# The last batch's routing chain and its scatters moved to earlier tiles of the expert loop

## The chip, the cores and the metric

The kernel runs on one core of one Trainium2 chip. The metric is the device time of one execution in microseconds (us); the kernel before takes 310.88 us, the median of 3 runs (310.45 to 312.26). Everything below that has a line number (L1319) refers to the code of the kernel before.

## The reference, cut to what matters

The input is x, 4 batches of 1024 tokens with 128 features. Two residual steps are computed:

```python
x = x + attention(layernorm(x))            # scores = (h*w_lhs) @ (h*w_rhs)^T, softmax, @ h; per batch
x = x + experts(layernorm(x))              # 8 experts, 128 -> 512 -> 128
# experts:
probs = softmax(xf @ router_w.T);  top 2 of 8, gates normalised to sum 1
h     = gelu_tanh(xf @ w_fc[e] + b_fc[e])
out   = h @ w_proj[e] + b_proj[e]
y     = sum over the two chosen experts of gate * out
```

The kernel computes only the two chosen experts of each token. So each token's normalised row is written ("scattered") to two places of a table in DRAM, sorted by expert, and expert tiles are read from there.

## The kernel before, in words

**Tiles.** There are 32 token tiles of 128 tokens, 8 for each of the B = 4 batches; a half batch of 4 tiles is a "unit" u (batch 3 holds units 6 and 7). The attention of the four batches runs first. Then comes the loop over 47 expert tiles (`NTILES`): 24 wide ones of 256 rows and 23 narrow ones of 128, in the sequence `ORDER`: the first 16 are wide, from k = 16 on one wide tile alternates with three narrow ones. Position k of the loop is a "step"; each engine has its own function `step(k, a)`, called by `run_each_tile`, and goes through its instructions in the order written. Only semaphores tie the engines together.

**TensorE, step k** (L1323): turn the rows of tile k+2 (`turn_slots`, L1276), up projection of tile k (`up`, L1289), down projection of tile k-2 (`down`, L1303). Tile 0's up comes before the loop. `down(k)` waits for the bias addition of tile k-2 (L1314), because two tiles share the PSUM buffer `av_ps`. At the end of step 4 stands `rank_round` for the last round, behind a wait for the second bias addition; it puts the ranks of batch 3's tokens within their experts into the second half of one `av_ps` bank (`rank_at`, L257). `down(3)`, in step 5, waits until VectorE has taken the ranks out (`ranks_kept`, L1311).

**VectorE, step k** (L1787): pieces of side work, then `keep_rows(k)` (five small operations on the rows of tile k: gates and result row numbers), `add_bias(k-3)` (L1772) and `gate(k-3)`. `add_bias(k-3)` waits for the up projection of tile k. The side work is:
- for batch 3: `take_stats2(7)` and `take_moments2(7)` (norm statistics of unit 7), the 12 operations of `picks` (choice of the two experts, `choose`), `find_gap`, `keep_ranks`, `find_slots` (slot numbers and gates written to `stage`), and `split_h2` for units 6 and 7 (the low half of the normalised rows);
- the tables that say which expert each tile has and where its rows start: `second_table` (tiles 8 to 15), `late_table` (16 to 23) and `small_table` (24 to 46), each some 28 small dependent operations handed out in pieces by `steps(table, n)`.

At the head of each table's first tile every engine that needs it loads the expert numbers from it into a register (`load_experts`), VectorE before its step 0.

**ScalarE, step k** (L1035): copy of the turned rows of tile k+2, gelu of tile k (four activations), and the normalised rows of batch 3 (`make_h2(u, t)`; then `high_h2(u)`), one tile t for each step. `make_h2(7, ...)` waits for `split_h2(6)` of VectorE, as both units use one buffer `h2`.

**GpSimd** (L867 to L899): first the 16 scatters of batch 2 (`dispatch(2, i)`, an indirect DMA of 128 rows each), with `scale_ln2(6)`, `scale_ln2(7)` (the inverse deviation and the shift of the norm) and `gate_powers` between them. Then, in step k, `give_back(k-4)`: one or two indirect DMAs that write the gated results of a tile; it waits for the up projection of tile k. In steps 6 and 7 stand the 16 scatters of batch 3 as two lumps of eight (`LAST_SCATTERS`). `dispatch(3, i)` waits for `split_h2` of its unit and for `meta_made`, the last operation of `find_slots`.

**SyncE** (L646 to L664): `load(k)` brings the rows of tile k from DRAM, eight tiles ahead of their use. Ahead of tile 8 it waits for the second table and for all scatters of batches 0 and 2; ahead of tile 16 for the third table and for all scatters of batches 1 and 3. From tile 8 on, `load(k)` waits for `keep_rows(k-7)`.

`find_gap` reads the inverse deviation of both units, so it waits for the second operation of `scale_ln2(7)` (L1556):

```python
dve.wait_ge(ln2_rstd, ROUNDS[r][1] // TU)
```

Of the kernel before, what the change touches and what calls it, by code (L numbers as in the profile page):

```python
# [23 lines left out]
def preln_attention_moe(nc, x, w_lhs, w_rhs, router_wT, w_fc, b_fc, w_proj, b_proj, out):  # L24
# [12 lines left out]
    B = 4  # L37
# [47 lines left out]
    with ExitStack() as ctx:  # L85
# [594 lines left out]
        def _(pool):  # L680
# [94 lines left out]
            def dispatch(b, i):  # L775

                t, k = divmod(i, K)
                n = b * BT + t
                pool.wait_ge(h2lo_made, n // TU + 1)
                pool.wait_ge(meta_made, next(r for r, (_, stop) in enumerate(ROUNDS) if n < stop) + 1)  # L780
                if n == 0:
                    pool.wait_ge(emptied, 32)
                pool.indirect_dma_start(out=slots[:, :], out_offset=bass.IndirectOffsetOnAxis(ap=slot[:, n, k:k + 1], axis=0),  # L783
                                        in_=stage[:, b % 2, t, :], in_offset=None).then_inc(dispatched[b % 2], 16)
# [85 lines left out]
            for i in range(5, 11):  # L870
                dispatch(B - 2, i)
            scale_ln2(2 * B - 1)
            for i in range(11, 15):
                dispatch(B - 2, i)
            gate_powers(len(ROUNDS) - 1)
            for i in range(15, SCATTERS):
                dispatch(B - 2, i)


            LAST_SCATTERS = {6: range(0, 8), 7: range(8, SCATTERS)}  # L880

            def give_back(k, a):

# [18 lines left out]
        def _(act):  # L902
# [35 lines left out]
            def make_h2(u, t):  # L938
                act.wait_ge(ln2_shift, u + 1)
                b = u // 2  # L940
                n = token_tile(u, t)
                if u >= 1:
                    act.wait_ge(h2lo_made, u)
                scale = rstd2[:, b % 2, (u % 2) * TU + t:(u % 2) * TU + t + 1]
                bias = shift2[:, u % 2, t:t + 1]
                act.activation(h2[:, t, :], res[:, n, :], ACT.Identity, bias=bias, scale=scale).then_inc(h2_made, 1)

            def high_h2(u):

                act.wait_ge(h2_made, TU * (u + 1))  # L950
                b = u // 2
                if b >= 2:
                    act.wait_ge(dispatched[b % 2], 16 * K * BT * (b // 2))
                high = stage[:, b % 2, (u % 2) * TU:(u % 2 + 1) * TU, :].bitcast(F16)[:, :, 0:D]
                act.activation(high, h2[:, :, :], ACT.Copy).then_inc(h2hi_made, 1)
# [79 lines left out]
            def step(k, a):  # L1035
                if tile_there(k + 2):
                    copy_xT(k + 2, (a + 2) % NB)
                if tile_there(k):
                    gelu(k, a)

                if k < 2:
                    make_h2(2 * B - 2, 2 + k)
                    if k == 1:
                        high_h2(2 * B - 2)
                if 2 <= k < 6:
                    make_h2(2 * B - 1, k - 2)
                    if k == 5:
                        high_h2(2 * B - 1)
            act.activation(gelu_ready[:, :], scale_down[:, 0:1], ACT.Gelu_apprx_tanh)
            act.wait_ge(table_made, 1)  # L1050
# [7 lines left out]
        def _(pe):  # L1058
# [244 lines left out]
            def down(k, a):  # L1303
                e = expert.pop(k)
                pe.wait_ge(gelu_done, k + 1)
                if k == 0:

                    pe.wait_ge(res_made, 2 * B)
                    pe.wait_ge(lgpart_made, 2 * B)
                if k == 3:  # L1310
                    pe.wait_ge(ranks_kept, len(ROUNDS))  # L1311
                if k >= 2:
                    pe.wait_ge(biased_made, k - 1)

                for h in range(halves_of(k)):
                    rows = slice(h * P, (h + 1) * P)
                    o = av_ps[:, a % 2, h * D:(h + 1) * D]
                    for c in range(HC):
                        mm = pe.matmul(o, hid[:, a % NH, c, rows], wpr[:, e, c, :], start=(c == 0 and h == 0), stop=(c == HC - 1), skip_group_check=True)  # L1319
                if k >= LATE:  # L1320
                    mm.then_inc(late_down, 1)

            def step(k, a):  # L1323
                if tile_there(k + 2):
                    turn_slots(k + 2, (a + 2) % NB)
                if 0 < k < NTILES:
                    up(k, a)
                if k >= 2:
                    down(k - 2, (a - 2) % NB)
                if k == 4:  # L1330

                    pe.wait_ge(biased_made, 2)
                    rank_round(len(ROUNDS) - 1)


# [16 lines left out]
        def _(dve):  # L1352
# [122 lines left out]
            def take_stats2(u):  # L1475
                dve.wait_ge(res_made, u + 1)
                for t in range(TU):
                    ins = dve.bn_stats(stats2[:, u % 2, t, :], res[:, token_tile(u, t), :])
                ins.then_inc(ln2_stats, 1)

            def take_moments2(u):
                dve.wait_ge(ln2_stats, u + 1)
                if u >= 2:
                    dve.wait_ge(ln2_mean, u - 1)
                for t in range(TU):
                    ins = dve.bn_aggr(moments2[:, u % 2, t, :], stats2[:, u % 2, t, :])
                ins.then_inc(ln2_moments, 1)
                dve.wait_ge(ln2_moments, u + 1)
                if u >= 2:
                    dve.wait_ge(ln2_rstd, u - 1)  # L1490
                dve.tensor_scalar(var2[:, u % 2, :], moments2[:, u % 2, :, 1], EPS, None, ALU.add).then_inc(ln2_var, 1)
# [24 lines left out]
            def picks(r):  # L1516

                mine = within(r)
                n = mine.stop - mine.start
                logits = lg[:, mine, :]  # L1520
                dve.wait_ge(lg_made, ROUNDS[r][1] // TU)
                if r >= 1:
                    dve.wait_ge(ranked, r)
                for k in range(K):
                    p, top, number = pick[k][:, mine, :], best[:, mine, k], first_id[k][:, mine]
                    route_settle()
                    route_link(dve.tensor_reduce(top, logits, AX_X, ALU.max))
                    yield
                    route_settle()
                    route_link(dve.tensor_tensor(p, logits, bc(top, n), ALU.is_equal))  # L1530
                    yield
                    route_settle()
                    route_link(dve.scalar_tensor_tensor(out=p, in0=p, scalar=-2.0 * E, in1=expert_id[:, mine, :],
                                                        op0=ALU.mult, op1=ALU.add))
                    yield
                    route_settle()
                    route_link(dve.tensor_reduce(number, p, AX_X, ALU.min))
                    yield
                    route_settle()
                    route_link(dve.tensor_tensor(p, p, bc(number, n), ALU.is_equal))  # L1540
                    yield
                    if k == 0:
                        route_settle()
                        route_link(dve.scalar_tensor_tensor(out=logits, in0=p, scalar=-3e38, in1=logits, op0=ALU.mult, op1=ALU.add))
                        yield
                route_settle()
                first, second = (pick[k][:, mine, :].rearrange("p (a t) e -> p a t e", t=TU) for k in range(K))
                dve.tensor_tensor(taken[:, halves(r), 0:TU, :], first, second, ALU.add).then_inc(taken_made, 1)
# [196 lines left out]
            small_table = make_table(dve, note, settle, 3)  # L1745
            last = len(ROUNDS) - 1
            choose = picks(last)

            digits = {}

# [35 lines left out]

            def step(k, a):  # L1787

                if k == 0:
                    take_stats2(2 * B - 1)  # L1790
                    take_moments2(2 * B - 1)
                if 1 <= k < 4:
                    steps(choose, (5, 5, 3)[k - 1])
                if k == 3:
                    find_gap(last)
                    split_h2(2 * B - 2)
                if k < 5:
                    steps(second_table, (3, 4, 4, 2, 20)[k])
                if k == 5:
                    keep_ranks(last)  # L1800
                    find_slots(last)
                if k == 7:
                    split_h2(2 * B - 1)
                if 6 <= k < 10:
                    steps(late_table, (5, 8, 8, 20)[k - 6])
                if 10 <= k < 14:
                    steps(small_table, (8, 8, 8, 20)[k - 10])
                if tile_there(k):
                    keep_rows(k, a)
                if k >= 3:  # L1810
                    add_bias(k - 3, (a - 3) % NB)
                    gate(k - 3, (a - 3) % NB)
# [48 lines left out]
```

## Time and profile before

| | |
|---|---|
| median of 3 runs | 310.88 us (310.45 to 312.26) |
| the profiled execution, first to last instruction | 352.5 us |
| its mean granted TensorE clock | 0.928 of full speed |
| busy: TensorE matmuls / VectorE / ScalarE / GpSimd | 281.2 / 230.5 / 197.3 / 178.5 us |
| attention of the four batches ends at about | 165.5 us |
| last matmul ends at about | 328.7 us |

The profile is of one execution. For it no other time is given than its span, 352.5 us; that is 41.6 us above the median of the runs. Times "at 180.0" are us from the start of that span. In its rows PE is the matmul side of TensorE, PEld its weight loads, DVE VectorE, ACT ScalarE, POOL GpSimd and SPq SyncE's queue. A number in brackets is time in which the engine sat idle just before, with what released it; "issue" and "remote" stand for a wait whose end the profile can't name.

### The profile page before, as it was taken

How to read it: one execution, taken by the hardware profiler on the slowest of the kernel's cores; microseconds unless marked ns; L12 is line 12 of the kernel's file. 1: busy time of each engine (PE TensorE's matmuls, PEld its weight loads, DVE VectorE, ACT ScalarE, POOL GpSimd, SP SyncE). 2: the span in 40 equal slices, each digit the busy share in tenths (PEclk: the TensorE clock that was granted, in tenths of full speed). 3: DMA queues.
4: the chain of work that ended last, by engine and by line, in shares of the span. 5: the costliest groups of instructions: out<-in, count | busy, mean ns of one | idle time of the engine just before them, and what ended most of it. 6: DMA issues, size and time to landing. Idle time of an engine off the chain costs nothing.

```text
span 352.5 us, 8201 instructions
## 1 busy us (share of the span) xinstructions
PE 281.2 (80%) x2223; PEld 247.1 (70%) x2223; DVE 230.5 (65%) x972; ACT 197.3 (56%) x427; POOL 178.5 (51%) x243
## 2 busy tenths in 40 slices
PE   7999999999949987799496353999969999978200
PEld 3689997989748975689486233999959989977200
DVE  4898988889636896887775224685545555634265
ACT  3363778873648634365694213577658888855100
POOL 8030260285757358585777575455554555444500
PEclk9999999999979999999999685899999999989855
DMA  6930000012110001014213221113222222210199
GB/s 214 420 145 0 3 0 3 0 38 87 55 40 32 2 23 48 31 48 126 68 48 108 70 71 53 47 40 94 74 73 80 70 62 79 65 37 32 37 376 338
DMA packets 15450, 28.51 MB, mean 81 GB/s; under 512 B 3904, under 2 KB 9920, under 8 KB 15152
## 3 DMA queue, kind: packets, MB, share of 16 engines
q1 hardware_dynamic: 10800, 17.93, 15.4%
q0 software_dynamic: 4608, 10.07, 8.6%
q8 instruction: 20, 0.33, 0.4%
q14 instruction: 22, 0.18, 0.2%
HBM read 15.83 MB, written 12.16 MB: 79 GB/s over the span
## 4 chain that ended last, share of the span: by engine, by line
PE 65%; DVE 12%; issue 10%; another core or an unknown queue 4%; ACT 3%; POOL 2%; DMA 2%; POOLq 0%; ACTq 0%; DVEq 0%; SPq 0%
PE av_ps L1319 19%; PE av_ps L1114 14%; PE sc_ps L1300 5%; PE sc_ps L1298 5%; PE sc_ps L1299 4%; DVE neg_piece L1435 4%; PE bank L1285 3%; PE sc_ps L1103 2%; DVE res L1823 2%; PE bank L1090 1%; PE bank L1099 1%; DVE res L1821 1%; PE bank L1092 1%; PE bank L1091 1%
## 5 line engine op out<-in xcount | busy, mean ns | idle before, releaser
L887 POOL DMA_INDIRECT results<-prob,result_row x71 | 68.2, 961 | 62.3 <-PE sc_ps L1300 26.6
L1319 PE MATMUL av_ps<-raw_proj,raw_fc 128*128 x568 | 78.1, 287 | 19.1 <-issue 16.0
L1319 PEld LDWEIGHTS av_ps<-raw_proj,raw_fc 128*128 128x128 f32 x568 | 70.9, 199 | 22.1 <-issue 21.7
L1031 ACT ACTIVATE raw_fc<-sc_ps,bfc,scale_down 128x256 f32<-128x256 f32 (+1 forms) x188 | 80.7, 516 | 3.7 <-remote 3.5
L783 POOL DMA_INDIRECT slots<-stage,slot x64 | 62.6, 978 | 30.4 <-issue 20.2
L1114 PE MATMUL av_ps<-h_all,prob 128*128 128x137 f32 x512 | 74.3, 288 | 0.1
L1114 PEld LDWEIGHTS av_ps<-h_all,prob 128*128 128x128 f32 x512 | 67.7, 192 | 4.2 <-DVE res L1463 1.4
L1777 DVE TENSOR_TENSOR h_all<-av_ps,bpr 128x256 f32<-128x256 f32 (+1 forms) x47 | 16.9, 360 | 63.5 <-remote 35.0
L1023 ACT ACTIVATE h_all<-bank 128x512 f16<-128x512 f16 (+1 forms) x47 | 23.0, 493 | 58.9 <-remote 36.1
L1298 PE MATMUL sc_ps<-h_all,wfc_hi 128*128 128x256 f16 (+1 forms) x188 | 44.2, 252 | 4.2 <-issue 2.9
L1300 PE MATMUL sc_ps<-h_all,wfc_lo 128*128 128x256 f16 (+1 forms) x188 | 44.1, 252 | 2.8 <-issue 2.8
L1299 PE MATMUL sc_ps<-h_all,wfc_hi 128*128 128x256 f16 (+1 forms) x188 | 44.3, 252 | 0.5 <-issue 0.5
L1435 DVE TENSOR_REDUCE neg_piece<-bank 128x1 f32<-128x512 f32 x32 | 22.0, 688 | 14.3 <-remote 6.4
L936 ACT ACTIVATE prob<-sc_ps 128x512 f32<-128x512 f32 x32 | 18.1, 599 | 11.5 <-PE sc_ps L1103 10.3
L1435 DVE TENSOR_REDUCE neg_piece<-sc_ps 128x1 f32<-128x512 f32 x32 | 21.9, 685 | 2.6 <-remote 1.4
L1298 PEld LDWEIGHTS sc_ps<-h_all,wfc_hi 128*128 x188 | 18.8, 100 | 6.8 <-issue 5.1
L926 ACT ACTIVATE again<-bank 128x512 f32<-128x512 f32 x16 | 9.6, 597 | 22.0 <-DVE neg_piece L1435 21.7
L1784 DVE TENSOR_SCALAR prob<-h_all,row_gate 128x128 f32<-128x128 f32 x71 | 20.0, 352 | 1.8 <-DVE h_all L1777 0.2
L1299 PEld LDWEIGHTS sc_ps<-h_all,wfc_hi 128*128 x188 | 18.8, 100 | 3.0 <-issue 2.0
L1300 PEld LDWEIGHTS sc_ps<-h_all,wfc_lo 128*128 x188 | 18.7, 100 | 2.6 <-issue 1.2
L1285 PE MATMUL bank<-ident,slots_in 128*128 128x128 f16 x142 | 16.1, 224 | 4.9 <-issue 4.9
L1090 PE MATMUL bank<-hT_hi,q_hi 128*128 128x512 f32 x32 | 14.6, 457 | 3.7 <-DVE next_slot L1570 2.1
(184 smaller groups left out, 516.7 us busy)
## 6 DMA issues: line engine op xcount, KB each, us to landing
slots_in<-slots SPq DMA_DIRECT2D x24, 132.0 KB
raw_fc<-in_w_fc_dram SPq DMA_DIRECT2D x1, 2048.0 KB, 11.3
raw_proj<-in_w_proj_dram SPq DMA_DIRECT2D x1, 2048.0 KB, 15.7
raw_fc<-results SPq DMA_DIRECT2D x4, 512.0 KB, 5.1
raw_proj<-results SPq DMA_DIRECT2D x4, 512.0 KB, 8.0
out_dram<-res SPq DMA_DIRECT2D x8, 256.0 KB, 6.1
res<-in_x_dram SPq DMA_DIRECT2D x3, 512.0 KB, 5.9
slots_in<-slots SPq DMA_DIRECT2D x23, 66.0 KB
```

What stands on the lines that cost most here:

```text
L783: pool.indirect_dma_start(out=slots[:, :], out_offset=bass.IndirectOffsetOnAxis(ap=slot[:, n, k:k + 1], axis=0), in_=stage[:, b % 2, t, :] ...
L887: pool.indirect_dma_start(out=results[:, :], out_offset=bass.IndirectOffsetOnAxis(ap=result_row[a][:, h:h + 1], axis=0), in_=gated[a][h], ...
L1023: act.activation(xT[:, a % NH, 0:n], bank[a % 2][:, :].bitcast(F16)[:, 0:n], ACT.Copy).then_inc(xT_made, 1)
L1031: ins = act.activation(hid[:, a % NH, c, 0:halves_of(k) * P], up_ps(k, c), ACT.Gelu_apprx_tanh, bias=bfc[:, e, c:c + 1], scale=scale_down[ ...
L1114: mm = pe.matmul(att[:, t, 0:AUG], probT[:, m % RING, t * P:(t + 1) * P], h_aug[:, b % 2, exp_rows(n), :], start=(n % BT == 0 and t % 2 == ...
L1285: mm = pe.transpose(o[:, part * w + h * P:part * w + (h + 1) * P], x, ident16[:, :])
L1298: pe.matmul(o, wfc_hi[:, e, of], xT[:, a % NH, 0:w], start=True, stop=False, skip_group_check=True)
L1299: pe.matmul(o, wfc_hi[:, e, of], xT[:, a % NH, w:2 * w], start=False, stop=False, skip_group_check=True)
L1300: mm = pe.matmul(o, wfc_lo[:, e, of], xT[:, a % NH, 0:w], start=False, stop=True, skip_group_check=True)
L1319: mm = pe.matmul(o, hid[:, a % NH, c, rows], wpr[:, e, c, :], start=(c == 0 and h == 0), stop=(c == HC - 1), skip_group_check=True)
L1435: dve.tensor_reduce(neg_piece[:, r // TU, r % TU, c:c + 1], block_bank(n), AX_X, ALU.max, negate=True).then_inc(max_made, 1)
L1784: ins = dve.tensor_scalar(gated[k % NR][h], biased[:, a % NH, h, :], row_gate[:, a, h:h + 1], None, ALU.mult)
```

## The change

The choice of experts of batch 3, with the norm statistics and `find_gap`, moves on VectorE out of steps 0 to 3 to a place ahead of step 0. `rank_round` moves on TensorE from the end of step 4 to the end of step 2 without its wait, and the wait for `ranks_kept` from `down(3)` to `down(1)`. `keep_ranks` moves from VectorE's step 5 to 3, `find_slots` from 5 to 4, `split_h2(6)` from 3 to 2, `split_h2(7)` from 7 to 5. On ScalarE the rest of unit 6's normalised rows are made in step 0, unit 7's two for each step in steps 2 and 3. On GpSimd `gate_powers` goes ahead of four scatters of batch 2, and the two lumps of scatters move from steps 6 and 7 to steps 4 and 6. Nothing is added or left out.

```diff
--- before.py
+++ after.py
@@ -870,14 +870,12 @@
             for i in range(5, 11):
                 dispatch(B - 2, i)
             scale_ln2(2 * B - 1)
-            for i in range(11, 15):
+            gate_powers(len(ROUNDS) - 1)
+            for i in range(11, SCATTERS):
                 dispatch(B - 2, i)
-            gate_powers(len(ROUNDS) - 1)
-            for i in range(15, SCATTERS):
-                dispatch(B - 2, i)
-
-
-            LAST_SCATTERS = {6: range(0, 8), 7: range(8, SCATTERS)}
+
+
+            LAST_SCATTERS = {4: range(0, 8), 6: range(8, SCATTERS)}
 
             def give_back(k, a):
 
@@ -1038,13 +1036,14 @@
                 if tile_there(k):
                     gelu(k, a)
 
-                if k < 2:
-                    make_h2(2 * B - 2, 2 + k)
-                    if k == 1:
-                        high_h2(2 * B - 2)
-                if 2 <= k < 6:
-                    make_h2(2 * B - 1, k - 2)
-                    if k == 5:
+                if k == 0:
+                    make_h2(2 * B - 2, 2)
+                    make_h2(2 * B - 2, 3)
+                    high_h2(2 * B - 2)
+                if 2 <= k < 4:
+                    make_h2(2 * B - 1, 2 * k - 4)
+                    make_h2(2 * B - 1, 2 * k - 3)
+                    if k == 3:
                         high_h2(2 * B - 1)
             act.activation(gelu_ready[:, :], scale_down[:, 0:1], ACT.Gelu_apprx_tanh)
             act.wait_ge(table_made, 1)
@@ -1307,7 +1306,7 @@
 
                     pe.wait_ge(res_made, 2 * B)
                     pe.wait_ge(lgpart_made, 2 * B)
-                if k == 3:
+                if k == 1:
                     pe.wait_ge(ranks_kept, len(ROUNDS))
                 if k >= 2:
                     pe.wait_ge(biased_made, k - 1)
@@ -1327,9 +1326,8 @@
                     up(k, a)
                 if k >= 2:
                     down(k - 2, (a - 2) % NB)
-                if k == 4:
-
-                    pe.wait_ge(biased_made, 2)
+                if k == 2:
+
                     rank_round(len(ROUNDS) - 1)
 
 
@@ -1745,6 +1743,10 @@
             small_table = make_table(dve, note, settle, 3)
             last = len(ROUNDS) - 1
             choose = picks(last)
+            take_stats2(2 * B - 1)
+            take_moments2(2 * B - 1)
+            steps(choose, 13)
+            find_gap(last)
 
             digits = {}
 
@@ -1786,20 +1788,15 @@
 
             def step(k, a):
 
-                if k == 0:
-                    take_stats2(2 * B - 1)
-                    take_moments2(2 * B - 1)
-                if 1 <= k < 4:
-                    steps(choose, (5, 5, 3)[k - 1])
+                if k == 2:
+                    split_h2(2 * B - 2)
                 if k == 3:
-                    find_gap(last)
-                    split_h2(2 * B - 2)
+                    keep_ranks(last)
+                if k == 4:
+                    find_slots(last)
                 if k < 5:
                     steps(second_table, (3, 4, 4, 2, 20)[k])
                 if k == 5:
-                    keep_ranks(last)
-                    find_slots(last)
-                if k == 7:
                     split_h2(2 * B - 1)
                 if 6 <= k < 10:
                     steps(late_table, (5, 8, 8, 20)[k - 6])
```

## Rows read from the trace of the kernel before

**Rows 1.** The page: busy time of TensorE, share of the span, instructions.
```profile
PE 281.2 (80%) x2223; PEld 247.1 (70%) x2223; DVE 230.5 (65%) x972; ACT 197.3 (56%) x427; POOL 178.5 (51%) x243
```

**Rows 2.** Busy by stretch: stretch, length, busy and instructions of five engines, clock, DMA.
```profile
190.60:200.30 9.70, 1.77 (x9) 0.93 (x8) 0.23 (x2) 0.00 (x0) 5.74 (x6) 0.78 0.26 77
...
205.40:218.00 12.60, 2.58 (x12) 1.52 (x10) 3.19 (x16) 2.42 (x5) 7.97 (x9) 0.67 0.23 70
```

**Rows 3.** The same view, one wide tile in the steady part.
```profile
223.84:227.16 3.32, 3.32 (x34) 3.19 (x34) 2.71 (x15) 2.42 (x5) 1.92 (x2) 1.00 0.14 43
```

**Rows 4.** Timeline, VectorE, attention's end to step 5: start, us, operation, idle before.
```profile
168.00 0.87 DVE L1478 BATCH_NORM_STATS2 stats<-res 128x6 f32<-128x128 f32 x4 [0.75 <-issue]
...
169.40 0.16 DVE L485 TENSOR_TENSOR per_expert<-per_expert,ends 128x8 f32<-128x8 f32 x1
...
173.09 0.23 DVE L1540 TENSOR_TENSOR pick<-pick,first_id 128x64 f32<-128x64 f32 x1 [0.49 <-DVE first_id L1537]
...
174.85 0.22 DVE L1544 SCALAR_TENSOR_TENSOR lg<-pick,lg 128x64 f32<-128x64 f32 x1
...
176.02 0.28 DVE L510 TENSOR_REDUCE sums<-chosen 128x16 f32<-128x128 f32 x1
...
178.80 0.17 DVE L522 TENSOR_TENSOR skipped<-tile_row,tile_last 128x8 f32<-128x8 f32 x1
...
180.00 0.42 DVE L1777 TENSOR_TENSOR h_all<-av_ps,bpr 128x256 f32<-128x256 f32 x1 [0.17 <-issue]
...
182.09 0.17 DVE L554 SCALAR_TENSOR_TENSOR tile_start<-of_expert,tile_last 128x8 int32<-128x8 f32 x1
...
182.98 0.42 DVE L1777 TENSOR_TENSOR h_all<-av_ps,bpr 128x256 f32<-128x256 f32 x1
...
185.24 0.23 DVE L1567 TENSOR_TENSOR rank<-av_ps,next_slot 128x64 f32<-128x64 f32 x1 [1.32 <-PE av_ps L1142]
...
187.38 0.17 DVE L1595 COPY stage<-row_id 128x8 f32<-128x8 f32 x1
```

**Rows 5.** Timeline, TensorE: down projection of tile 1, rank round, down of tile 3.
```profile
177.52 1.95 PE L1319 MATMUL av_ps<-raw_proj,raw_fc 128*128 x16
...
183.46 0.21 PE L1136 MATMUL av_ps<-taken,before 128*128 128x80 f16 x1 [0.65 <-issue]
...
185.86 2.05 PE L1319 MATMUL av_ps<-raw_proj,raw_fc 128*128 x16 [0.34 <-issue]
```

**Rows 6.** Timeline, ScalarE: copy of the turned rows of tile 3.
```profile
173.33 0.60 ACT L1023 ACTIVATE h_all<-bank 128x512 f16<-128x512 f16 x1 [3.26 <-remote]
```

**Rows 7.** Timeline, GpSimd: deviation of unit 7, gate powers, scatters.
```profile
172.10 1.05 POOL L745 TENSOR_TENSOR rstd<-var,minus_half 128x4 f32<-128x4 f32 x1
...
178.86 1.67 POOL L792 TENSOR_TENSOR gate<-euler,gap 128x8 f32<-128x8 f32 x1
...
180.73 1.03 POOL L783 DMA_INDIRECT slots<-stage,slot  x1 [0.20 <-issue]
...
188.34 0.96 POOL L783 DMA_INDIRECT slots<-stage,slot  x1 [0.32 <-issue]
...
197.17 0.96 POOL L783 DMA_INDIRECT slots<-stage,slot  x1 [0.31 <-issue]
```

**Rows 8.** SyncE's waits between 180 and 190: us, times, longest.
```profile
SPq L654 <- DMA slots<-stage,slot: 1.4, 1, 1.4
```

**Rows 9.** DMA busy tenths, 40 slices from 220 to 226; timeline, SyncE: load of tile 16.
```profile
DMA  5700000009100000017785100000000000000570
...
221.74 0.33 SPq L662 DMA_DIRECT2D slots_in<-slots  x1
```

**Rows 10.** Busy by stretch, as rows 2, two at half clock; timeline, TensorE.
```profile
100.50:107.30 6.80, 4.21 (x14) 3.73 (x15) 3.38 (x15) 5.09 (x11) 3.45 (x5) 0.50 0.07 22
...
312.10:315.50 3.40, 3.40 (x17) 3.34 (x18) 1.75 (x12) 2.81 (x8) 1.92 (x2) 0.50 0.06 19
...
311.96 2.40 PE L1319 MATMUL av_ps<-raw_proj,raw_fc 128*128 x10 [1.85 <-DVE h_all L1777]
```

## The prediction

> **What bounds the kernel now.** I read the page first: TensorE's matmuls fill 80% of the span [rows 1], so the question is where it waits. The busy table by stretch comes next, because the profiled execution is 41.6 us longer than the median and I must know what in it is real. It has holes: from 190.6 to 200.3 TensorE is busy 1.77 us of 9.7, VectorE 0.23 and ScalarE 0, while GpSimd goes on with its scatters; from 205.4 to 218 TensorE is busy 2.58 us of 12.6 [rows 2]. It loses some 18 us in these two alone, and ScalarE sits idle 3.26 us before 173.33 for nothing that the profile can name, in a smaller one [rows 6]. If all of them belonged to the plain runs, these could not be 41.6 us shorter. So I take the holes for a burden of the profiled execution, lay every duration out without them, and carry only the difference over to the median. Without holes the wide tiles are bound by TensorE: one takes 3.32 us, busy from end to end, with VectorE at 2.7 and GpSimd at 1.9 [rows 3]; I split it into 1.5 for turning and up and 1.8 for down. What is left is the passage from attention to step 6, then tile 16, the first whose rows need every scatter of batch 3.
>
> **The passage before.** The timeline of VectorE shows the chain. Logits end at 167.25; then a register load of the expert numbers, 0.75 ("issue"), then work from 168.0 until the first bias addition at 180.0 [rows 4]. Of these 12.0 us, 0.17 are a wait and 1.35 three pauses of 0.45 between operations that otherwise follow within 0.03 (one of the three stands there) and fall in the hole of rows 6, which leaves 10.5 us of work; without the hole the addition is at 178.5. TensorE starts down(1) at 177.52 in the trace [rows 5], which without ScalarE's 3.26 is 174.3; down(2) it reaches at 174.3 + 1.8 + 1.5 = 177.6 and waits for the bias, until 179.0. down(2) ends at 180.8. The second bias addition comes 2.98 later than the first [rows 4], over at 181.9; rank_round waits for it (0.65 in the trace [rows 5]) and runs 0.4. With its turning and up, down(3) starts at 183.9 to 184.1 and isn't held by the ranks, whether I take the 1.32 in front of their removal [rows 4] as real or as a hole; the 0.34 before down(3) [rows 5] goes the same way. TensorE is free for step 6 at 185.9. There it wants the rows of tile 8. The last scatter of batch 2 starts at 180.73 [rows 7]; SyncE waits 1.4 us for it beyond the table at 182.26 [rows 4, 8], to 183.7, so 2.97 us lie between the scatter's start and its release. A load needs 0.75 to be issued, its packets end 1.7 after 221.74, and I add 0.7 for the report, an estimate: of the scatter's 2.97, 1.03 are its own instruction and the rest, 1.94, are packets and report, of which I give the report a third [rows 7, 9]. That makes 3.2 in all. So the rows are there at 186.9, and **step 6 starts at 186.9**.
>
> **The passage after.** Norm statistics now follow at once at 167.25. They take 1.4 (168.0 to 169.4); the twelve choice operations take 2.8, at 0.235 each from the five between 174.85 and 176.02 [rows 4]. find_gap's first operation ends at 171.7, and now it must wait: the inverse deviation comes off GpSimd at 172.10 + 1.05 = 173.15 [rows 7], behind six scatters of batch 2 that nothing moves. That is a new wait of 1.4 us, and everything on VectorE is queued behind it: the register load (0.75, no longer beside anything), the remaining 6.1 us of the 10.5, and keep_ranks, 0.34. Together 173.15 + 7.2 = 180.35 for the first bias addition, 1.85 later than before. In that order keep_ranks stands 1.0 before it (the piece from 178.80 [rows 4]): ranks out at 179.3. Here is the cost: the wait for them sits at down(1), which was free at 174.3, instead of at down(3). So TensorE waits 5 us there. From 179.3 it runs down(1), step 4, step 5: 1.8 + 3.32 + 3.32 = 8.45, to 187.8. Does anything hold it again? Second bias addition: 180.35 + 0.9 + find_slots 1.87 (its last operation ends at 187.55, it begins 0.34 after 185.24) + 2.07 to 185.2, over at 185.6; down(3) is at 186.0, no wait. Table 2: 184.4, plus 3.2 is 187.6 for tile 8's rows: no wait, by 0.2. Batch 2's last scatter: gate_powers 1.67 runs ahead of it instead of behind four others, its start is at 180.4. ScalarE makes two normalised rows in a step where it made one, and waits for split_h2(6) until 177.5 in both orders (178.80 less 1.35 before; 173.15 plus the register load, two steps' side work and itself after). With two such rows at some 0.5, copy and gelu of tile 3 (2.42 together [rows 3]) end near 181, and down(3), which starts at 186, covers them with 5 us. Without the cover each 1 us there would cost 1. So **step 6 starts at 187.8: +0.9**. Bounds: -1.0, if the two idle times of rows 5 just go and nothing takes their place; +1.9, the whole delay of the bias addition.
>
> **Tile 16.** Scatters and give-backs go at 1.26 us each on GpSimd (188.34 to 197.17 for seven [rows 7]), one behind the other. Before: give-back of tile 1 waits for up(5), 184.1, the first lump starts at 187.0, and eight scatters, two give-backs and eight scatters later the last one has started at 187.0 + 17 x 1.26 = 208.4; plus 2.97 and 3.2, rows there at 214.6. TensorE would want them eight wide tiles after step 6, 186.9 + 26.6 = 213.5: a wait of 1.1 us which the trace does not show, as the holes gave GpSimd time. After: the first lump waits only for find_slots, 183.1; then 8 + 4 + 8 items, the last starts at 183.1 + 19 x 1.26 = 207.0, rows there at 213.2. TensorE wants them at 187.8 + 26.6 = 214.4: no wait. The third and fourth tables stay in their steps, and load(17)'s table is due a step before its use, in both. **Sum:** 214.4 against 214.6, -0.2 us; behind that both are the same.
>
> How long a scatter takes to report matters here. The rows give 2.97 from start to release [rows 7, 8]. [...]
>
> **The rivals.** A measurement of this kernel can tell about 0.5%, 1.55 us, from no change; the forecast is inside it.
> [...]
> *Slower, 314.1.* One mechanism: the wait of 5 us at down(1) is in one piece where before it was 1.4, 1.1 and 1.0. From 100.5 on, where TensorE is busy only 4.21 of 6.8 us, the clock was halved for all 6.8 [rows 10]; with TensorE busy throughout that costs 3.4 us: -0.2 + 3.4 = +3.2. It decides from the point where that one wait is long enough for a fall, and step 6 then comes at 191. For it: the length. Against: the move works only if VectorE is as late as I sum. [...]
> *The holes are real.* If scatters slow the other engines in plain runs too, a lump beside the crowded steps 4 and 5 costs more than beside 6 and 7, and lumps apart less than lumps in a row: I can give only 5 us either way, 306 or 316. *It does nothing:* ranks and scatters are hidden anyway, 310.9, which no measurement separates from the forecast.
>
> **How the numbers follow.** Forecast with the do-nothing case 0.45, faster by the clock or by a free passage 0.24, slower by the clock 0.23, holes 0.08, split evenly. So faster 0.28, same 0.45, slower 0.27. The time is 310.88 - 0.2 = 310.7. The forecast's own range is 309.4 to 312.4 (-1.5 to +1.5 by the bounds of the passage and of the report time). For 8 in 10 it must reach both clock cases, 308.4 to 314.2; only the holes' 5 us and the tails of both lie outside.
>
> **What would show it.** In the profile after: VectorE idle before find_gap's second operation by 1 to 1.5 us, released by GpSimd; keep_ranks at about 179 and one TensorE wait ahead of down(1) of 4 to 6 us; no wait before down(3); the first lump right behind the last scatter of batch 2 with 1 to 2 us between; load of tile 16 two steps or more ahead of its use. The granted clock from 179 to 187 decides between forecast and slower. It would be wrong if down(1) starts by 176, if tile 8's rows come late, or if the holes move with the lumps and the median moves with them.

## The result: slower, by the one long wait and the clock behind it

The changed kernel takes 313.12 us (median of 7 runs, 312.29 to 314.21) beside 310.88 us for the kernel before: ratio 1.007, 95% interval 1.0049 to 1.0092. A second series gave 312.91 against 310.09, ratio 1.0088 (1.0063 to 1.0113). The forecast was no change, 310.7. The time lies inside the range of 308.4 to 314.2, near the rival "slower, 314.1".

The profile of the changed kernel has no holes; its span is 310.6 us. So from here on it is compared with a second profile of the kernel before, taken in the experiments, which has none either (span 308.3). In both the turn of tiles 0 and 1 starts at 153.1 to 153.2, in the profile shown ahead of the prediction at 161.7: subtract 8.6 from the times of the prediction to find them here.

TensorE between attention and the turn of tile 16, kernel before, timeline of the clean profile:

```profile
170.87 3.67 PE L1319 MATMUL av_ps<-raw_proj,raw_fc 128*128 x16 [2.58 <-DVE h_all L1777]
174.33 0.25 PE L1136 MATMUL av_ps<-taken,before 128*128 128x80 f16 x1
...
176.16 1.95 PE L1319 MATMUL av_ps<-raw_proj,raw_fc 128*128 x16
178.06 0.40 PE L1285 MATMUL bank<-ident,slots_in 128*128 128x128 f16 x4
...
206.10 0.40 PE L1285 MATMUL bank<-ident,slots_in 128*128 128x128 f16 x4 [1.12 <-DMA slots_in<-slots]
```

The same of the changed kernel (its L1318 is L1319 before, its L1284 is L1285):

```profile
171.58 3.78 PE L1318 MATMUL av_ps<-raw_proj,raw_fc 128*128 x16 [6.28 <-DVE next_slot L1568]
175.15 0.64 PE L1284 MATMUL bank<-ident,slots_in 128*128 128x128 f16 x4
...
182.31 0.39 PE L1284 MATMUL bank<-ident,slots_in 128*128 128x128 f16 x4
...
208.87 0.39 PE L1284 MATMUL bank<-ident,slots_in 128*128 128x128 f16 x4
```

The row with 6.28 is down(1) behind its wait for the ranks. It takes 3.78 us where a down takes 1.95 (the row at 176.16). Tile 8 is turned at 182.31 instead of 178.06, 4.3 us later. Then the wait for the rows of tile 16 is gone: from the turn of tile 8 to that of tile 16 the kernel before takes 28.0 us and the changed one 26.6, the 8 x 3.32 of [rows 3]. The idle times of 0.65 and 0.34 us that [rows 5] show ahead of the rank round and of down(3) are not there in the clean profile (its rows at 174.33 and 176.16 have none).

The busy table by stretch gives the clock: it is the figure behind the five busy times, ahead of DMA share and GB/s. First the kernel before, then the changed one:

```profile
163.00:171.00 8.00, 5.42 (x53) 4.89 (x53) 7.35 (x40) 4.46 (x10) 6.43 (x9) 1.00 0.13 43
171.00:174.40 3.40, 3.40 (x17) 3.34 (x18) 2.80 (x16) 3.40 (x9) 2.90 (x3) 0.50 0.13 41
174.40:179.00 4.60, 4.58 (x51) 4.11 (x50) 3.78 (x23) 3.41 (x8) 3.44 (x4) 1.00 0.37 105
```
```profile
163.00:169.40 6.40, 2.31 (x29) 1.74 (x27) 3.58 (x21) 2.68 (x6) 5.72 (x7) 1.00 0.09 28
169.40:176.20 6.80, 4.62 (x23) 4.39 (x24) 6.14 (x40) 4.56 (x10) 3.36 (x5) 0.50 0.13 42
```

Both kernels fall to half clock (0.50 in the table) in the passage: the one before for 3.4 us behind a wait of 2.58, the changed one for 6.8 us during and behind a wait of 6.28. The fall in the kernel before was hidden from me by the holes: in the disturbed execution TensorE's idle time was spread over six places between 167 and 186, of 0.34 to 1.74 us each, and the clock was full at down(2) and around it (1.00 from 176 to 191).

VectorE of the changed kernel, timeline. It shows the chain of the prediction link by link:

```profile
162.99 0.16 DVE L1552 TENSOR_TENSOR step_down<-best 128x8 f32<-128x8 f32 x1
164.98 0.20 DVE L1557 TENSOR_TENSOR gap<-step_down,rstd 128x8 f32<-128x8 f32 x1 [1.83 <-issue]
165.93 0.17 DVE L485 TENSOR_TENSOR per_expert<-per_expert,ends 128x8 f32<-128x8 f32 x1 [0.74 <-issue]
...
170.93 0.22 DVE L1565 TENSOR_TENSOR rank<-av_ps,next_slot 128x64 f32<-128x64 f32 x1
...
172.28 0.42 DVE L1779 TENSOR_TENSOR h_all<-av_ps,bpr 128x256 f32<-128x256 f32 x1
...
174.80 0.17 DVE L1593 COPY stage<-row_id 128x8 f32<-128x8 f32 x1
...
177.67 0.42 DVE L1779 TENSOR_TENSOR h_all<-av_ps,bpr 128x256 f32<-128x256 f32 x1 [0.78 <-PE sc_ps L1299]
```

And GpSimd of the changed kernel, which ends the first of these waits with the inverse deviation at 163.84 + 1.05, and whose first lump starts after 2.53 us of waiting for find_slots:

```profile
163.84 1.05 POOL L745 TENSOR_TENSOR rstd<-var,minus_half 128x4 f32<-128x4 f32 x1
...
175.75 0.96 POOL L783 DMA_INDIRECT slots<-stage,slot  x1 [2.53 <-DVE stage L1593]
```

### The profile page after: what moved, and what is told of

Its sections match the earlier page's. It is cut to its first block, busy times and chain, and to the rows that moved or that the text cites. A ratio compares the mean times of both kernels' runs of the same rounds, so it can differ in the third digit from the quotient of the medians.

```text
span 310.6 us, 8201 instructions
## 1 busy us (share of the span) xinstructions
PE 269.2 (87%) x2223; PEld 241.7 (78%) x2223; DVE 230.1 (74%) x972; ACT 196.4 (63%) x427; POOL 178.4 (57%) x243
## 4 chain that ended last, share of the span: by engine, by line
PE 59%; issue 11%; POOL 10%; DVE 7%; ACT 5%; DMA 4%; SPq 1%; POOLq 1%; DVEq 0%; ACTq 0%
PE av_ps L1318 21%; PE av_ps L1113 10%; POOL slots L783 7%; PE sc_ps L1297 5%; PE sc_ps L1298 4%; PE sc_ps L1299 4%; DMA raw_proj<-results 3%; DVE neg_piece L1433 3%; PE bank L1284 2%; PE sc_ps L1102 1%; ACT h_all L907 1%; PE bank L1089 1%; PE bank L1091 1%; PE bank L1090 1%; ACT prob L934 1%
## 5 line engine op out<-in xcount | busy, mean ns | idle before, releaser
L1318 PE MATMUL av_ps<-raw_proj,raw_fc 128*128 x568 | 74.2, 282 | 6.3 <-DVE next_slot L1568 6.3
L1318 PEld LDWEIGHTS av_ps<-raw_proj,raw_fc 128*128 128x128 f32 x568 | 68.7, 196 | 7.3 <-issue 7.0
L1113 PE MATMUL av_ps<-h_all,prob 128*128 128x137 f32 x512 | 73.2, 285 | 0.6 <-DVE lg_part L1464 0.5
L1113 PEld LDWEIGHTS av_ps<-h_all,prob 128*128 128x128 f32 x512 | 66.8, 190 | 4.5 <-DVE res L1461 1.7
L1297 PE MATMUL sc_ps<-h_all,wfc_hi 128*128 128x256 f16 (+1 forms) x188 | 43.0, 248 | 1.1 <-ACT raw_fc L1029 1.1
L1298 PE MATMUL sc_ps<-h_all,wfc_hi 128*128 128x256 f16 (+1 forms) x188 | 43.0, 247 | 0.0
L1299 PE MATMUL sc_ps<-h_all,wfc_lo 128*128 128x256 f16 (+1 forms) x188 | 42.9, 247 | 0.0
L1786 DVE TENSOR_SCALAR prob<-h_all,row_gate 128x128 f32<-128x128 f32 x71 | 19.1, 313 | 1.8 <-DVE h_all L1779 0.2
L1297 PEld LDWEIGHTS sc_ps<-h_all,wfc_hi 128*128 x188 | 18.5, 98 | 2.4 <-issue 1.5
L1298 PEld LDWEIGHTS sc_ps<-h_all,wfc_hi 128*128 x188 | 18.4, 98 | 0.9
L944 ACT ACTIVATE h<-res,shift,rstd 128x128 f32<-128x128 f32 x32 | 14.2, 486 | 7.0 <-DVE stage L1496 3.9
```

Of the source, the lines that this page charges most:

```text
L1113: mm = pe.matmul(att[:, t, 0:AUG], probT[:, m % RING, t * P:(t + 1) * P], h_aug[:, b % 2, exp_rows(n), :], start=(n % BT == 0 and t % 2 == ...
L1297: pe.matmul(o, wfc_hi[:, e, of], xT[:, a % NH, 0:w], start=True, stop=False, skip_group_check=True)
L1298: pe.matmul(o, wfc_hi[:, e, of], xT[:, a % NH, w:2 * w], start=False, stop=False, skip_group_check=True)
L1299: mm = pe.matmul(o, wfc_lo[:, e, of], xT[:, a % NH, 0:w], start=False, stop=True, skip_group_check=True)
L1786: ins = dve.tensor_scalar(gated[k % NR][h], biased[:, a % NH, h, :], row_gate[:, a, h:h + 1], None, ALU.mult)
```

## The experiments

Each kernel was timed against the kernel before on the same chip; ratios are to it. In the three series that kernel took 310.24 us (experiments 1 to 4), 310.42 us (5 to 8) and 310.09 us (9 to 11), so between series it is the ratios that compare.

**1. The kernel before once more, for a clean profile** (no edit).

> The kernel before, unchanged, for a profile in which, I hope, the holes are absent, as in the profile of the changed kernel. If the holes are a burden of one profiled execution: span near 309, rank round and down projections laid out as the prediction has them (step 6 at about 17 to 18 us behind the first turn, TensorE waiting some 3 to 4 us in pieces of 1 to 2 us between attention and step 6, clock full there) and a wait of about 1 us ahead of the turn of tile 16. If the holes belong to the kernel: they are there again and the span is far above 311.

310.05 us (one run), span 308.3, no holes: they were a burden of one profiled execution, since the same program has none here. The wait at tile 16 is there, 1.12 us. The pieces of the passage are not as laid out: one of 2.58 us at down(2), none ahead of the rank round, and the clock is not full. The reports of the last scatter could now be read, on the timelines of GpSimd and of SyncE:

```profile
200.67 0.96 POOL L783 DMA_INDIRECT slots<-stage,slot  x1 [0.30 <-issue]
```
```profile
203.71 0.33 SPq L662 DMA_DIRECT2D slots_in<-slots  x1
```

From the scatter's start to the load's issue it is 3.04 us, of which I had given 0.75 to issuing: 2.3 for the scatter, not 2.97. The rows of tile 8 say the same: the last scatter of batch 2 starts at 172.68, and SyncE's wait for it ends at 175.0, 2.6 us behind the second table (172.42); the load goes out 0.8 us later, at 175.82. From the issue at 203.71 to the turn at 206.10 it is 2.4, as summed.

**2. The wait filled with work.** The changed kernel; TensorE multiplies constants while it waits.

```diff
                 if k == 1:
+                    for _ in range(44):
+                        mm = pe.matmul(av_ps[:, 1, 0:256], busy[:, 0:P], busy[:, 0:256], ...)
+                    mm.then_inc(filled, 1)
                     pe.wait_ge(ranks_kept, len(ROUNDS))
...
                 if k == 3:
+                    dve.wait_ge(filled, 1)
                     keep_ranks(last)
```

> The changed kernel with 44 matmuls of 256 columns on constants ahead of the wait in front of down(1), into the half of the bank that down(1) overwrites; the removal of the ranks waits for the last of them, which it would be behind anyway. The wait itself stays as long. Theory clock: the fall to half clock from 169.4 to 176.2 is gone and the 3.4 us with it: 309.7, faster than before. Theory queue on VectorE (the 6.3 us of wait alone make the change slow): 313.1 as the changed kernel.

310.06 us, ratio 0.9994 (0.9982 to 1.0006). The busy table and the timeline of TensorE:

```profile
163.00:169.40 6.40, 6.40 (x68) 5.66 (x68) 3.56 (x21) 2.86 (x7) 5.73 (x7) 1.00 0.11 36
169.40:176.20 6.80, 5.44 (x52) 4.97 (x50) 6.18 (x38) 5.50 (x12) 3.36 (x5) 1.00 0.12 40
```
```profile
165.32 4.97 PE L1312 MATMUL av_ps<-busy 128*128 128x256 f16 x44
171.65 2.05 PE L1322 MATMUL av_ps<-raw_proj,raw_fc 128*128 x16 [1.36 <-DVE next_slot L1572]
...
180.17 0.39 PE L1285 MATMUL bank<-ident,slots_in 128*128 128x128 f16 x4
...
206.73 0.39 PE L1285 MATMUL bank<-ident,slots_in 128*128 128x128 f16 x4
```

down(1) starts at 171.65 as before the filling (171.58), so the wait for the ranks is untouched; only the clock is full now, and down(1) takes 2.05. That alone brings the change back level with the kernel before: without the fall of the clock, nothing of the loss is left. The passage is still the longer one, and the last two rows show it: counted from the first turn, tile 8 is turned 2.0 us later than in the kernel before (forecast: 0.9), instead of 4.3, so the fall was worth 2.3 us there. Tile 16, which no longer waits, is turned only 0.6 us later. Filling the wait isn't the only way to take the loss away: experiment 7 does it at half clock, with the wait 2 us shorter.

**3. The ranks taken out two steps sooner.**

```diff
-                if k == 3:
+                if k == 1:
                     keep_ranks(last)
```

> The changed kernel with the removal of the ranks at the head of VectorE's step 1 instead of step 3. Theory clock and wait: down(1) starts at about 167.6 instead of 171.6, in the profile's time, the one wait of 6.3 us becomes pieces of 2.3, 1.8 and 1.2 us, the clock stays full, step 6 comes 2.8 us sooner: 310.3. Theory that the scatters or ScalarE's moved rows make it slow: 313.1.

309.65 us (310.3 expected), ratio 0.9982 (0.9966 to 0.9998). So neither the moved scatters nor ScalarE's moved rows make the change slow, as both are still in this kernel. Tile 8 is turned at 179.43, 2.9 us sooner than in the changed kernel (2.8 expected). down(1) starts at 167.91 behind 2.56 us, down(3) waits 1.01:

```profile
167.91 2.62 PE L1318 MATMUL av_ps<-raw_proj,raw_fc 128*128 x16 [2.56 <-DVE next_slot L1568]
...
177.54 2.05 PE L1318 MATMUL av_ps<-raw_proj,raw_fc 128*128 x16 [1.01 <-DVE h_all L1779]
```

One expectation failed: the clock isn't full, it is halved for 3.4 us from 169.2, after one wait of 2.56; the piece of 1.8 that I expected at down(2) isn't there. The position of `keep_ranks` in VectorE's queue is what made the wait long.

**4. The lumps of scatters back at steps 6 and 7**, all else changed.

```diff
-            LAST_SCATTERS = {4: range(0, 8), 6: range(8, SCATTERS)}
+            LAST_SCATTERS = {6: range(0, 8), 7: range(8, SCATTERS)}
```

> The changed kernel with the two lumps of scatters back at steps 6 and 7. Theory tile 16 (its rows wait for the last scatter, 2.97 us from its start, and the load, 3.2 us): the last scatter starts at about 204.6 instead of 199.8, the rows are there at 210.8, TensorE wants them at 208.9: 1.9 us slower than the changed kernel, 315.0. Theory that the scatters are hidden anyway: 313.1.

314.09 us (4 runs), ratio 1.0116 (1.0093 to 1.0139); the changed kernel has 1.0070, and 1.0088 in its second series. So by the runs the move of the lumps is worth 0.9 to 1.4 us, and against the second series the intervals overlap. The profile is clearer: tile 16 is turned 1.5 us later than in the changed kernel (208.87), with a wait of 1.40 ahead of it. Both are less than the 1.9 expected:

```profile
210.34 0.40 PE L1284 MATMUL bank<-ident,slots_in 128*128 128x128 f16 x4 [1.40 <-DMA slots_in<-slots]
```

The wait at tile 16 is there, as it is in the kernel before, and it is not there in the changed one: the part of the change that was to help does help.

**5. The kernel before with its own wait filled**, 20 such matmuls ahead of down(2).

```diff
+                if k == 2:
+                    for _ in range(20):
+                        mm = pe.matmul(av_ps[:, 1, 256:512], busy[:, 0:P], busy[:, 0:256], ...)
+                    mm.then_inc(filled, 1)
                 if k >= 2:
                     pe.wait_ge(biased_made, k - 1)
...
                 dve.wait_ge(*down_done(k))
+                if k == 1:
+                    dve.wait_ge(filled, 1)
```

> The kernel before with 20 matmuls of 256 columns on constants ahead of down(2)'s wait for the bias (2.58 us in its clean profile, followed by 3.4 us at half clock). They write the unused half of the other bank, and the second bias addition waits for the last of them. Theory: the half clock is gone and step 6 comes 1.7 us sooner, but the last scatter of batch 3 hangs on GpSimd's queue and comes only some 0.3 us sooner, so the wait at tile 16 grows from 1.1 to about 2.5 us and takes it back: 309.9. Rival, that the clock's cost comes through to the end whole: 308.5.

310.76 us, ratio 1.0016 (0.9990 to 1.0042): no gain, as forecast, but not given back where I said. The timeline of TensorE (L1324 is the down, L1137 the rank round, L1286 the turn):

```profile
170.88 2.05 PE L1324 MATMUL av_ps<-raw_proj,raw_fc 128*128 x16 [0.34 <-DVE h_all L1784]
173.85 0.21 PE L1137 MATMUL av_ps<-taken,before 128*128 128x80 f16 x1 [0.92 <-DVE h_all L1784]
...
178.17 0.40 PE L1286 MATMUL bank<-ident,slots_in 128*128 128x128 f16 x4 [0.47 <-DMA slots_in<-slots]
```

The clock is 1.00 from 160 to 280. down(2) is 1.6 us shorter, and behind it come a wait of 0.92 for the second bias addition and one of 0.47 for the rows of tile 8; tile 8 is turned at 178.17 against 178.06. The wait at tile 16 is 1.34 us, not the 2.5 expected, as step 6 doesn't come sooner. In the kernel before, the half clock runs beside waits that would be there anyway, and costs nothing that these runs can show. The price of this fall is not its length halved, 1.7 us, but what is left of that behind the next waits, here nothing.

**6. The lumps alone moved** in the kernel before.

```diff
-            LAST_SCATTERS = {6: range(0, 8), 7: range(8, SCATTERS)}
+            LAST_SCATTERS = {4: range(0, 8), 6: range(8, SCATTERS)}
```

> The kernel before with nothing but the lumps of scatters at steps 4 and 6. They wait for find_slots, which VectorE still does in its step 5, done at 177.0 in the clean profile; from there 8 scatters, 4 give-backs, 8 scatters at 1.265 us: the last starts at 201.0 instead of 200.7. Theory: nothing gained, 310.4. Rival, that the position of the lumps alone frees tile 16: 308.9.

312.21 us, ratio 1.0043 (1.0014 to 1.0071): not level but slower. The last scatter starts at 201.75 (201.0 expected, 200.67 in the kernel before), the wait at tile 16 has grown, and behind it the clock falls (timeline, then busy table):

```profile
207.09 0.40 PE L1285 MATMUL bank<-ident,slots_in 128*128 128x128 f16 x4 [2.28 <-DMA slots_in<-slots]
```
```profile
204.00:208.00 4.00, 1.55 (x16) 1.16 (x15) 1.35 (x8) 1.48 (x4) 2.87 (x3) 1.00 0.38 103
208.00:211.40 3.40, 3.40 (x19) 2.91 (x17) 0.96 (x5) 1.26 (x3) 2.72 (x3) 0.50 0.52 142
```

So sooner scatters need a sooner find_slots; that part of the change must go with them. A wait at tile 16 can thus have half clock behind it: 3.4 us at 0.50 behind these 2.28 us, while the kernel before, with 1.12 us there, has 1.00 from 204 to 212. The twelve runs of this kernel fall into two groups: six take 310.0 to 311.9 us at a mean clock of 0.959 to 0.964, six take 312.5 to 314.2 us at 0.950 to 0.957, and the profiled one is of the second. The fall at tile 16 may thus come in only a part of the executions, with the 1.3 us as a middle of both kinds; no profile of the first group was taken, so this is not shown.

**7. find_gap put off to step 1**, ranks where the change has them.

> The changed kernel with find_gap alone put at the head of VectorE's step 1, ranks still removed in step 3. The wait of 1.8 us for GpSimd goes, so down(1) starts 1.8 us sooner and its wait falls from 6.3 to 4.5 us. If the half clock stays 6.8 us: 311.3. If it shrinks to 3.4 us as in the kernel before: 309.6. If VectorE's wait doesn't matter: 313.1.

310.77 us, ratio 1.0003 (0.9983 to 1.0024). The wait at down(1) is 4.30 us instead of 6.28, the clock is halved for 6.8 us all the same:

```profile
169.69 3.78 PE L1318 MATMUL av_ps<-raw_proj,raw_fc 128*128 x16 [4.30 <-DVE next_slot L1568]
```

With the half clock still 6.8 us I expected 311.3, and it is 0.5 less. Tile 8 is turned at 180.38, 1.9 us sooner than in the changed kernel. VectorE's wait for GpSimd, with everything queued behind it, was worth some 2.2 us at the end (313.0 to 310.8; 2.1 to 2.6 by the ratios to 1.0070 and 1.0088). So this kernel is level with the kernel before although its clock falls as long as that of the changed one: the loss is the sum of a longer passage and the clock, and taking away either is enough.

**8. Both together: find_gap and the ranks at step 1.**

```diff
-            find_gap(last)
...
-                if k == 3:
+                if k == 1:
                     keep_ranks(last)
+                    find_gap(last)
```

> The changed kernel with find_gap behind the expert numbers' load and step 0, at the head of step 1, and the removal of the ranks there too. VectorE no longer waits 1.8 us for GpSimd with everything behind it. Theory queue: down(1) starts 1.9 us sooner than with the early ranks alone, the bias additions 1.8 us sooner, step 6 at 178.1 instead of 179.4 (bounded by the rows of tile 8), clock full: 308.3. Rival, that GpSimd's gate powers, now 0.4 us later, hold batch 2's last scatter and so tile 8: 309.3 or more.

308.90 us, ratio 0.9947 (0.9926 to 0.9969): faster than both kernels. Its waits are 0.31, 1.76, 0.96 and 0.72 (at tile 8, for its rows), and the clock doesn't fall between 160 and 280:

```profile
167.23 2.05 PE L1318 MATMUL av_ps<-raw_proj,raw_fc 128*128 x16 [0.31 <-DVE next_slot L1568]
172.57 2.08 PE L1318 MATMUL av_ps<-raw_proj,raw_fc 128*128 x16 [1.76 <-DVE h_all L1778]
177.15 2.05 PE L1318 MATMUL av_ps<-raw_proj,raw_fc 128*128 x16 [0.96 <-DVE h_all L1778]
179.92 0.40 PE L1284 MATMUL bank<-ident,slots_in 128*128 128x128 f16 x4 [0.72 <-DMA slots_in<-slots]
```

It is 0.6 above the 308.3 expected. The profiled execution is the slowest of the twelve (310.73 us): its clock is halved from 21.8 to 25.2 too, in the attention part, which no edit touches, and its first turn is at 154.7 instead of 153.2. Less these 1.5 us, tile 8 is turned at 178.4, where 178.1 was expected. What the rest of the 0.6 is stays open.

**9. The changed kernel again** (no edit).

> The changed kernel once more, beside the same kernels as the two below. All theories: a ratio of 1.007 to the kernel before, 312.5; its profile again with one wait of 6.3 us ahead of down(1) and 6.8 us at half clock.

312.91 us, ratio 1.0088, as quoted above, with a wait of 6.27 us at down(1) and 6.8 us at half clock.

**10. One lump of 16 scatters at step 4**, on top of experiment 8.

```diff
-            LAST_SCATTERS = {4: range(0, 8), 6: range(8, SCATTERS)}
+            LAST_SCATTERS = {4: range(0, SCATTERS)}
```

> The kernel with find_gap and the ranks at step 1, and all 16 scatters of batch 3 in one lump at step 4. In its profile the rows of tile 16 are already there 1.4 us ahead of need. Theory that tile 16 is covered there: no change, 308.9. Rival, that GpSimd's later give-backs hold something: slower by 0.5 us or more.

308.86 us, ratio 0.9961 (0.9946 to 0.9976): as expected no change from experiment 8 that the runs can tell (0.9947, 0.9926 to 0.9969).

**11. On top of that, find_slots behind step 4's bias addition and gate_powers behind all scatters of batch 2.**

```diff
-                if k == 4:
-                    find_slots(last)
...
                     gate(k - 3, (a - 3) % NB)
+                if k == 4:
+                    find_slots(last)
...
-            gate_powers(len(ROUNDS) - 1)
             for i in range(11, SCATTERS):
                 dispatch(B - 2, i)
+            gate_powers(len(ROUNDS) - 1)
```

> As the one-lump kernel, with find_slots behind the bias addition and gate of step 4 and gate_powers behind all scatters of batch 2. The bias addition that down(3) waits for (0.96 us) comes 1.9 us sooner, table 2 also, batch 2's last scatter 1.65 us sooner (the turn of tile 8 waits 0.72 us for its rows). Theory: both waits go, 1.7 us less than the one-lump kernel, 307.2, since the one lump still brings tile 16's rows in time. Rival, that the clock or tile 16 takes it back: 308.9.

308.65 us, ratio 0.9956 (0.9939 to 0.9973): the rival's side; 1.7 us had been expected, and 0.2 are not to be told from nothing. In the profile the wait of 0.96 is gone, tile 8 is turned at 177.05 instead of 178.42, still behind a wait (0.65), and the last matmul ends 1.3 us sooner, counted from the first turn. But the end of the loop is now GpSimd's. Busy table, 262 to 284, first this kernel, then the kernel before; GpSimd's is the fifth busy figure:

```profile
262.00:284.00 22.00, 18.69 (x206) 17.98 (x203) 11.69 (x60) 14.64 (x39) 16.77 (x18) 0.97 0.18 56
```
```profile
262.00:284.00 22.00, 21.36 (x234) 20.51 (x230) 13.38 (x71) 17.27 (x46) 13.46 (x15) 1.00 0.18 55
```

18 give-backs at 1.26 us are 22.7 us: no room is left. In the kernel before there are 15. The last give-back starts 4.8 us behind the last matmul's end (285.53 against 280.76) where before it was 3.7 (287.10 against 283.43). In experiment 10 the last matmul ends at 282.15 and the last give-back starts at 285.82, 3.7 behind it. So between the two kernels the matmuls end 1.4 us sooner and the give-backs only 0.3, and 0.2 is what the runs show. From 255 on GpSimd starts one give-back each 1.26 us without a break here, where in experiment 10 it still has two. No run took give-backs away to show that the backlog alone holds the end.

## Why the prediction was wrong, point by point

- **Holes.** Right: absent from all later profiles, and the rival that they belong to the kernel falls. Moved by 8.6, the forecast for the kernel before had tile 8 turned at 178.3 and tile 16 at 206.0; measured 178.06 and 206.10. That this is so close is in part luck. I had three waits of 1.4, 1.1 and 1.0 us at full clock; measured is one of 2.58, and then 3.4 us at half clock. The rows of tile 8 end the passage in both accounts, and for them the last scatter started later than forecast (172.68 against 172.1) and reported sooner (2.3 against 2.97). The 0.75 for issuing a load stands in no row that I showed; 0.8 is what experiment 1 has.
- **Order of VectorE's chain after.** Right within 0.9 us up to find_slots: the wait in find_gap 1.83 (1.4), the register load 0.74 (0.75), the ranks out at 171.3 (170.7), the first bias addition at 172.28 (171.75), find_slots done at 175.0 (174.5), the lump behind it with 2.53 us between (1 to 2). down(1) waits 6.28 us (5): it begins 0.9 later, and TensorE arrives 0.4 sooner. The second bias addition starts at 177.67, 1.1 later than forecast, as it waits 0.78 us for TensorE. One slip in the sum: find_slots by its own rows is 1.97 us, not 1.87 (187.55 less 185.58), which changes nothing.
- **The step that failed** is "From 179.3 it runs down(1), step 4, step 5: 1.8 + 3.32 + 3.32 = 8.45". Those are durations at full clock, behind a wait that the same paragraph makes 5 us long. Measured, from 171.58 to the turn of tile 8 at 182.31, it is 10.73: down(1) 3.6 until the next turn, step 4 3.84, step 5 3.32. That is 2.3 us too little, 0.9 more come from the later start, and the bound of +1.9 for the passage was too low: it measured +4.3, 182.31 against 178.06. The clock stood there as a rival of 23%, though the sum itself had already produced its condition. Experiment 2 decides: with the same wait and full clock the passage is +2.0, and the time is that of the kernel before.
- **Tile 16.** The mechanism is right: wait of 1.12 in the kernel before (1.1 forecast), none after, back again in experiment 4. Its worth is 0.9 to 1.4 us by the runs of experiment 4 and 1.5 us by its profile, where I had 1.1. But two errors cancelled in its working: a scatter reports after 2.3 us, not 2.97, and the last one started later than summed (200.67; the forecast, moved, was 199.8). The figure 2.97 was read at 180 to 184 in the disturbed execution. The bound of the report time that the forecast's own range counts with is shown by no run; what experiment 1 showed is the 2.3 us. The sign "load of tile 16 two steps or more ahead of its use" was just missed: it goes out at 202.85, 6.0 us or 1.8 steps ahead.
- **The rival "slower".** Its mechanism, place and half clock of 6.8 us are what happened. Its price of 3.4 us for the clock was too high: it was 2.3, since TensorE is still waiting for the first 2.2 of the 6.8 us, and its end of 314.1 is 1.0 to 1.2 above the measured ones. That it had step 6 right all the same (191, moved 182.4; measured 182.31) is luck, as the later start of 0.9 made up for that. The stretch from 100.5 that it drew on [rows 10] belongs to the disturbed execution; no other profile has half clock there.
- **Faster by a free passage** was wrong: the passage is +4.3, not -1.0. **Faster by the clock** was too. No run shows the term behind its chance and behind the 308.4 of the 8 in 10 range, a fall behind the wait at tile 16 of the kernel before: in its clean profile the wait there is 1.12 us and the clock 1.00, from 174.4 to the last matmul's end at 283.4. The 3.4 us at half clock that start at 312.10, behind a wait of 1.85 us [rows 10], are in the disturbed execution alone.

## What to carry to other kernels

A wait moved earlier in the consumer has to be met by its producer moved earlier in the producer's own queue, with everything that is ahead of it there; here the positions of `keep_ranks` and `find_gap` are the difference between 1.007 and 0.995. Add short waits of TensorE up piece by piece, since in these runs one long wait had half clock beside or behind it as well, 3.4 us of it with waits from 2.28 us and 6.8 us with waits from 4.30 us, and pieces of up to 1.8 us in the passage had none; and price the clock by what stands behind it, for the fall of 3.4 us that experiment 5 took away was free, as the next waits, 0.92 and 0.47 us, would have come anyway. Where a profiled execution is far longer than the runs, take a second profile before working to a microsecond.

## What the runs showed of the hardware

- In the undisturbed profiles, from the passage to tile 16: waits of TensorE in one piece and the stretch at half clock (0.50) beside or behind them: 0.3 to 1.8 us, none; 2.28, 2.56, 2.58 and 2.61 us, 3.4 us each; 4.30, 6.27, 6.28 and 6.31 us, 6.8 us each.
- 44 matmuls on constants, 4.97 us in a wait of 6.3, go with a clock of 1.00 through the passage (experiment 2), and so do 20 of them, 2.35 us in a wait of 2.6 (experiment 5); without them it is 0.50 for 6.8 and for 3.4 us.
- One execution of a program was profiled with TensorE, VectorE and ScalarE nearly stopped for 9.7 us (busy 1.77, 0.23 and 0 us) and slow for 12.6 us (busy 2.58, 3.19 and 2.42 us) [rows 2], while GpSimd's scatters went on at their 1.26 us; the twelve other profiles, one of the same program and eleven of close relatives, show nothing of the kind (spans of 306.5 to 312.9 us). What holds them up was not found.
